# A gated recurrent update on three vector-engine instructions, with doubled states and the middle graphs written out

**Trace summary.** How to read it: one execution, slowest core, us unless ns; L and a number is a source line. 1 busy time by engine, 2 the same in 40 slices (tenths; PEclk the granted TensorE clock), 3 DMA queues, 4 the chain that set the end, 5 groups by cost and what they waited for, 6 DMA issues and landing times. The chain is left out here.

```text
span 520.6 us, 8596 instructions
## 1 busy us (share of the span) xinstructions
PE 466.6 (90%) x2547; PEld 378.1 (73%) x2547; DVE 453.5 (87%) x1045; ACT 358.4 (69%) x641; POOL 206.3 (40%) x212
## 2 busy tenths in 40 slices
PE   4799998989989898998989899898989999898665
PEld 3577676877878787687878778687877878776555
DVE  3768898998989999798989989799998989997854
ACT  3355665876769596676959677595967769585465
POOL 2124465363535335353533535353353536140400
PEclk9789999999999999999999999999999999999979
DMA  6520030301203020020303020030302000000001
GB/s 173 200 82 0 2 101 1 102 1 45 79 21 101 22 101 21 28 75 20 101 20 101 21 66 35 22 101 20 101 20 73 27 21 0 20 2 20 22 0 41
DMA packets 26736, 26.17 MB, mean 50 GB/s; under 512 B 840, under 2 KB 18512, under 8 KB 26704
## 3 DMA queue, kind: packets, MB, share of 16 engines
q1 hardware_dynamic: 26704, 25.83, 15.4%
HBM read 21.63 MB, written 4.19 MB: 50 GB/s over the span
## 5 line engine op out<-in xcount | busy, mean ns | idle before, releaser
L302 POOL TENSOR_TENSOR diff<-hT,gn 128x512 f32<-128x512 f32 x42 | 63.1, 1501 | 124.2 <-ACT gn L469 124.2
L1135 PE MATMUL X<-A_ring,nat_hi 128*128 128x512 f32 x192 | 79.8, 415 | 4.8 <-DVE A_ring L738 1.8
L1135 PE MATMUL X<-A_ring,nat_lo 128*128 128x512 f32 x192 | 77.1, 402 | 0.0
L874 DVE SCALAR_TENSOR_TENSOR prob<-e 128x512 f32<-128x512 f32 x64 | 63.3, 989 | 12.7 <-ACT e L493 12.7
L1253 PE MATMUL G<-hp,probT 128*128 128x128 f32 x512 | 67.5, 276 | 0.7 <-issue 0.7
L1253 PEld LDWEIGHTS G<-hp,probT 128*128 128x128 f32 x512 | 63.3, 192 | 2.2 <-issue 0.9
L492 ACT ACTIVATE e<-g,nb 128x512 f32<-128x512 f32 x64 | 46.6, 728 | 5.7 <-DVE nb L867 5.7
L1135 PEld LDWEIGHTS X<-A_ring,nat_hi 128*128 128x128 f32 x192 | 36.9, 192 | 14.6 <-DVE nat_lo L771 3.0
L419 ACT CAST hT_hi<-hT 128x512 fp32r<-128x512 f32 x27 | 16.8, 621 | 44.6 <-DVE hT L818 44.6
L469 ACT ACTIVATE gn<-npre,vecs 128x512 f32<-128x512 f32 x48 | 34.5, 719 | 18.5 <-DVE npre L796 18.5
L777 DVE TENSOR_TENSOR agg_lo<-X,agg_hi 128x512 fp32r<-128x512 f32 x48 | 32.9, 684 | 15.7 <-ACT agg_hi L431 15.7
(11 more groups left out here) (137 smaller groups left out, 1241.3 us busy)
## 6 DMA issues: line engine op xcount, KB each, us to landing
adj_raw<-in_adj SPq DMA_DIRECT2D x16, 1024.0 KB, 6.5
x_ring<-in_x SPq DMA_DIRECT2D x16, 256.0 KB, 2.8
out_x<-out_sb SPq DMA_DIRECT2D x16, 256.0 KB, 2.2
wih_in<-in_L_gnn_w_ih SPq DMA_DIRECT2D x1, 192.0 KB, 3.0
wl_in<-in_L_gnn_weight SPq DMA_DIRECT2D x1, 192.0 KB, 3.6
whh_in<-in_L_gnn_w_hh SPq DMA_DIRECT2D x1, 192.0 KB, 3.6
w_in<-in_L_gnn_W SPq DMA_DIRECT2D x1, 64.0 KB
vec_in<-in_L_gnn_b_ih SPq DMA_DIRECT2D x1, 1.5 KB
```

Of the source, the lines that this page charges most:

```text
L302: pool.tensor_tensor(diff[:], hT[s][:], gn[:], ALU.subtract).then_inc(diff_done, 1)
L874: dve.scalar_tensor_tensor(out=prob[:, c], in0=e1[:, c % 2], scalar=1.0, in1=e2[:, c % 2], op0=ALU.mult, op1=ALU.max, accum_out=psums[:, k ...
L1135: mm = pe.matmul(X[:], part[s][:, c], A_ring[:, (k - s) % RING, c], start=(c == 0 and part is nat_hi), stop=(c == C - 1 and part is nat_lo))
```

**Starting point.**

- median of 3 runs: 521.2 us (520.87 to 521.23)
- span of the profiled execution, from its first to its last instruction: 520.6 us
- PE busy: 466.6 us, 90%
- DVE busy: 453.5 us, 87%
- ACT busy: 358.4 us, 69%
- POOL busy: 206.3 us, 40%
- mean granted TensorE clock: 0.982 of full speed

**Task.**

```python
h = maximum(layernorm(x), 0)
A = (adj != 0)
for i in range(3):
    m = h @ weight[i]
    aggr = einsum('bst,bsd->btd', A, m)
    gi, gh = aggr @ w_ih.T + b_ih, h @ w_hh.T + b_hh
    r, z = sigmoid(i_r + h_r), sigmoid(i_z + h_z)
    n = tanh(i_n + r * h_n)
    h = (1 - z) * n + z * h
x = x + h
h = maximum(layernorm(x), 0) @ W.T
e = leaky_relu(h @ a1 [rows] + h @ a2 [columns], 0.2)
x = x + softmax(where(adj > 0, e, -9e15)) @ h
```

**Modification.** The states are kept doubled: the first normalization's scale is multiplied by two (a factor of 0.25 on the variance ahead of the power -1/2), the weights that meet a state are halved, and the residual halves the result. With H for the doubled state, the update becomes three instructions on DVE: `kept` = (tz + 1) * H, `fresh` = (tz - 1) * gn, and the new H = kept / 2 - fresh. POOL's `diff` goes, as does DVE's where DVE had it. `keep` does not read the candidate. The hardware loop goes: the twelve middle iterations are written out, with constant counts. A cut of the diff, in which the weight and scale edits stand once each:

```diff
-        def rolled(eng, full):
-            with eng.Fori(GB, B, RING) as start:
-                for k in range(RING):
-                    full(start + k, k)
+        def every_graph(full):
+            for i in range(GB, B):
+                full(i, i % RING)
...
-                    pool.tensor_scalar(ve1[:], mv1[:, :, 1], EPS, None, ALU.add).then_inc(eps1_done, 1)
+                    pool.tensor_scalar(ve1[:], mv1[:, :, 1], EPS, 0.25, ALU.add, ALU.mult).then_inc(eps1_done, 1)
...
-            def difference(i, k, s):
-                if on(i, s):
-                    if steps_before(i, s):
-                        pool.wait_ge(zd_done, before(i, s))
-                    pool.wait_ge(gn_done, through(i, s))
-                    pool.tensor_tensor(diff[:], hT[s][:], gn[:], ALU.subtract).then_inc(diff_done, 1)
...
-                        act.wait_ge(zd_done, before(i, s))
+                        act.wait_ge(fresh_done, before(i, s))
...
-                dve.tensor_copy(wlT[:], HN[:, 0:3 * D]).then_inc(wlT_done, 1)
+                dve.tensor_scalar(wlT[:], HN[:, 0:3 * D], 0.5, None, ALU.mult).then_inc(wlT_done, 1)
...
-                dve.tensor_copy(whT[:, 0:2 * D], Z[:, 0:2 * D])
-                dve.tensor_scalar(whT[:, 2 * D:], Z[:, 2 * D:3 * D], 0.5, None, ALU.mult).then_inc(whT_done, 1)
+                dve.tensor_scalar(whT[:, 0:2 * D], Z[:, 0:2 * D], 0.5, None, ALU.mult)
+                dve.tensor_scalar(whT[:, 2 * D:], Z[:, 2 * D:3 * D], 0.25, None, ALU.mult).then_inc(whT_done, 1)
...
-            def difference(i, k, s):
+            def keep(i, k, s):
                 if on(i, s):
-                    dve.wait_ge(gn_done, through(i, s))
-                    dve.tensor_tensor(diff[:], hT[s][:], gn[:], ALU.subtract).then_inc(diff_done, 1)
-
-            def weighted(i, k, s):
+                    if steps_before(i, s):
+                        dve.wait_ge(h_done, before(i, s))
+                    dve.wait_ge(tz_done, through(i, s))
+                    dve.scalar_tensor_tensor(out=kept[:], in0=tz[:], scalar=1.0, in1=hT[s][:], op0=ALU.add,
+                                             op1=ALU.mult).then_inc(kept_done, 1)
+
+            def renew(i, k, s):
                 if on(i, s):
                     dve.wait_ge(tz_done, through(i, s))
-                    dve.wait_ge(diff_done, through(i, s))
-                    dve.scalar_tensor_tensor(out=zd[:], in0=tz[:], scalar=1.0, in1=diff[:], op0=ALU.add,
-                                             op1=ALU.mult).then_inc(zd_done, 1)
+                    dve.wait_ge(gn_done, through(i, s))
+                    dve.scalar_tensor_tensor(out=fresh[:], in0=tz[:], scalar=-1.0, in1=gn[:], op0=ALU.add,
+                                             op1=ALU.mult).then_inc(fresh_done, 1)
...
-                    dve.wait_ge(zd_done, through(i, s))
-                    dve.scalar_tensor_tensor(out=hT[s + 1][:], in0=zd[:], scalar=0.5, in1=gn[:], op0=ALU.mult,
-                                             op1=ALU.add).then_inc(h_done, 1)
+                    dve.wait_ge(kept_done, through(i, s))
+                    dve.wait_ge(fresh_done, through(i, s))
+                    dve.scalar_tensor_tensor(out=hT[s + 1][:], in0=kept[:], scalar=0.5, in1=fresh[:], op0=ALU.mult,
+                                             op1=ALU.subtract).then_inc(h_done, 1)
...
-                    dve.tensor_tensor(x2[:, k % 2], x_ring[:, (k + 1) % RING], own[:].rearrange("p (c d) -> p c d", c=C),
-                                      ALU.add).then_inc(x2_done, 1)
+                    dve.scalar_tensor_tensor(out=x2[:, k % 2], in0=own[:].rearrange("p (c d) -> p c d", c=C), scalar=0.5,
+                                             in1=x_ring[:, (k + 1) % RING], op0=ALU.mult, op1=ALU.add).then_inc(x2_done, 1)
...
```

More of the change, by code:

```diff
@@ L122, in graph_block @@
         npre = sb("npre", [P, N])
-        diff = sb("diff", [P, N])
-        zd = sb("zd", [P, N])
+        kept = sb("kept", [P, N])
+        fresh = sb("fresh", [P, N])
         x2 = sb("x2", [P, 2, C, D])
@@ L175, in graph_block @@
         hnb_done, tr_done, tz_done, gn_done = (sem(n) for n in ("hnb_done", "tr_done", "tz_done", "gn_done"))
-        rv_done, npre_done, diff_done = sem("rv_done"), sem("npre_done"), sem("diff_done")
-        zd_done, h_done = sem("zd_done"), sem("h_done")
+        rv_done, npre_done, kept_done = sem("rv_done"), sem("npre_done"), sem("kept_done")
+        fresh_done, h_done = sem("fresh_done"), sem("h_done")
         hi_done = [sem(f"hi_done{s}") for s in range(LAYERS)]
@@ L245, in body @@
                     sp.dma_start(out_v[i - (GB + 1)], out_sb[:]).then_inc(stored, 16)
[L247 to L253, removed]
+            for i in range(ITERATIONS + 1):
                 body(i, i % RING)
@@ L330, in full @@
                 natural_low0(i, k)
-                difference(i, k, 2)
                 scale2(i, k)
@@ L334, in full @@
                 normed2(i, k)
-                difference(i, k, 1)
-                difference(i, k, 0)
                 state_low(i, k, 1)
@@ L343, in _ @@
             natural_low0(1, 1)
-            difference(1, 1, 1)
             state_low(1, 1, 2)
@@ L347, in _ @@
             state_low(1, 1, 1)
-            difference(2, 2, 2)
             natural_low0(2, 2)
-            difference(2, 2, 1)
             state_low(2, 2, 2)
@@ L353, in _ @@
             state_low(2, 2, 1)
-            difference(3, 3, 2)
             scale2(3, 3)
@@ L358, in _ @@
             normed2(3, 3)
-            difference(3, 3, 1)
             state_low(3, 3, 2)
             state_low(3, 3, 1)
-            rolled(pool, full)
-            difference(16, 0, 2)
+            every_graph(full)
             centre2(16, 0)
@@ L607, in _ @@
             values(3, 3)
-            rolled(act, full)
+            every_graph(full)
             own_candidate(16, 0, 2)
@@ L903, in full @@
                 before_tanh(i, k, 2)
+                keep(i, k, 2)
                 x2_stats(i, k)
@@ L907, in full @@
                 state_low(i, k, 0)
-                weighted(i, k, 2)
+                renew(i, k, 2)
                 reset(i, k, 1)
@@ L914, in full @@
                 mask(i, k)
-                weighted(i, k, 1)
+                keep(i, k, 1)
+                renew(i, k, 1)
                 new_state(i, k, 1)
@@ L921, in full @@
                 natural_low(i, k, 2)
-                weighted(i, k, 0)
+                keep(i, k, 0)
+                renew(i, k, 0)
                 new_state(i, k, 0)
@@ L944, in _ @@
             before_tanh(0, 0, 0)
-            difference(0, 0, 0)
-            weighted(0, 0, 0)
+            keep(0, 0, 0)
+            renew(0, 0, 0)
             new_state(0, 0, 0)
@@ L960, in _ @@
             neighbours_low(1, 1, 0)
-            weighted(1, 1, 1)
+            keep(1, 1, 1)
+            renew(1, 1, 1)
             new_state(1, 1, 1)
@@ L966, in _ @@
             natural_low(1, 1, 2)
-            difference(1, 1, 0)
             x_mean(2, 2)
-            weighted(1, 1, 0)
+            keep(1, 1, 0)
+            renew(1, 1, 0)
             new_state(1, 1, 0)
@@ L977, in _ @@
             neighbours_low(2, 2, 1)
-            weighted(2, 2, 2)
+            keep(2, 2, 2)
+            renew(2, 2, 2)
             natural_high0(2, 2)
@@ L984, in _ @@
             neighbours_low(2, 2, 0)
-            weighted(2, 2, 1)
+            keep(2, 2, 1)
+            renew(2, 2, 1)
             new_state(2, 2, 1)
@@ L991, in _ @@
             x_stats(3, 3)
-            difference(2, 2, 0)
-            weighted(2, 2, 0)
+            keep(2, 2, 0)
+            renew(2, 2, 0)
             new_state(2, 2, 0)
@@ L1006, in _ @@
             natural_high0(3, 3)
-            weighted(3, 3, 2)
+            keep(3, 3, 2)
+            renew(3, 3, 2)
             reset(3, 3, 1)
@@ L1013, in _ @@
             neighbours_low(3, 3, 0)
-            weighted(3, 3, 1)
+            keep(3, 3, 1)
+            renew(3, 3, 1)
             new_state(3, 3, 1)
@@ L1018, in _ @@
             natural_low(3, 3, 2)
-            difference(3, 3, 0)
-            weighted(3, 3, 0)
+            keep(3, 3, 0)
+            renew(3, 3, 0)
             new_state(3, 3, 0)
             state_high(3, 3, 1)
-            rolled(dve, full)
+            every_graph(full)
             scores(16, 0)
@@ L1037, in _ @@
             neighbours_low(16, 0, 1)
-            weighted(16, 0, 2)
+            keep(16, 0, 2)
+            renew(16, 0, 2)
             probabilities(16, 0, 2)
@@ L1044, in _ @@
             probabilities(16, 0, 3)
-            difference(16, 0, 1)
-            weighted(16, 0, 1)
+            keep(16, 0, 1)
+            renew(16, 0, 1)
             new_state(16, 0, 1)
@@ L1061, in _ @@
             probabilities(17, 1, 3)
-            difference(17, 1, 2)
-            weighted(17, 1, 2)
+            keep(17, 1, 2)
+            renew(17, 1, 2)
             new_state(17, 1, 2)
@@ L1377, in _ @@
             project(3, 3)
```

(2 more changed lines are left out.)

**Predicted.** A ring bounds each middle graph: 24.92 us set by DVE, 1.13 projection, 0.39 waiting, 3.46 back to DVE. Terms -12.8, -2.8, +1.8 and 0 gave -13.8, from 521.2 to 507.4 us; range 503 to 515.

**After the run.** New time over old: 0.9669, so faster.

The changed kernel takes 503.82 us (median of 4 runs, 503.65 to 504.07) beside 521.04 for the kernel before (4 runs, 520.64 to 521.23): 17.2 us less, a ratio of 0.9669 with a 95% interval of 0.9653 to 0.9685. The forecast was 507.4, with 503 to 515 around it. The span of the profiled execution is 502.1; the earlier trace rows come from one of 520.6.

A forecast was written before the change was run, and what follows sets the result against it.

The forecast's parts named there:

- The mechanism: In middle graphs hT_lo, mask and prob on DVE wait for POOL's 128x512 operation, ending 0.54 to 0.56 or 1.09 us later.
- DVE's stretch: From layer 2's agg_lo to the projection: two keeps +1.20, hT_lo -0.80, mask -1.08, together -0.68 us a graph.
- prob still once at about 1.45: In each middle graph one prob on DVE stays long, about 1.45 us, because h2n is still on POOL.
- PE's wait behind the projection: PE's 0.39 us wait for layer 2's hT_lo, after the projection in each middle graph, was to go.
- The jumps: The loop's two jumps back, in middle graphs taking 31.29 and 31.24 us, were to go: -2.8 us together.
- The register arithmetic ... nothing: Removing the loop's register arithmetic was to gain nothing, since it sits between rows already following at 0.60 us.
- the 1.07 forecast: Each of 12 middle graphs was to shorten by 1.07 us, to a period of 28.8.
- Before the loop: Nine steps ahead of the middle graphs: +1.8 us, the middle of bounds +5.4 and -1.8.
- After it: Three steps behind the middle graphs: 0 us, with bounds -1.4 and +1.2.
- The sum: Whole kernel: -12.8 for middle graphs, -2.8 jumps, +1.8 ahead of them, 0 behind, together -13.8 us.
- the time around the span: Outside the profiled span: 0.6 us, the runs' median 521.2 less the span 520.6, taken to stay the same.
- The rule on the number of operations: Advice to minimize DVE operations; by it alone keep is a plain loss of 1.20 us a graph.

The follow-up runs named there:

- the last version: Changed kernel, but in middle graphs POOL starts nat_lo after prob 1, layer 2's keep follows x2's statistics, and ACT makes h2n: 491.0 us, ratio 0.9429.

**Why the prediction was right, step by step.**

**The mechanism** was right, and is shown from both sides: rows grow when a POOL operation is put beside them and shrink when it is taken away, and the end follows POOL's by 0.54 to 0.56, for the mask by 1.08 to 1.10, in the middle graphs of every kernel here that still has such rows (the last version has none). The Trainium skill, "SBUF — State Buffer", section "SBUF: two separate sides", states it as a rule: DVE and GpSimd share a pair of ports. A DVE instruction in a two-port mode, or one with two SBUF inputs against a GpSimd one that reads SBUF, needs it; whoever starts first has it for the whole instruction, and the other fully blocks. The rows agree, with those numbers, and with agg_lo, one input in PSUM, at 0.68 beside x2c. The mask has one SBUF input, so by the page it would have to run in a two-port mode; no row here tells the mode.

**DVE's stretch**: forecast -0.68 a graph. It is 24.21 in the changed kernel (from agg_lo, 28.51 ahead of 262.68, to the projection at 258.38), 24.92 before: -0.71. hT_lo's slot fell by 0.83, the mask's by 1.08, and each keep took 0.60. A slot is the time from an instruction's start to the next one's. That the fourth prob stays long at 1.45 held as well. But "prob still once at about 1.45" was short by one: the first prob is held too, and the prediction did not see it. In its own graph, before the change, that prob ended at 250.32, 0.55 after POOL's nat_lo (249.77):

```profile
248.85 1.47 DVE L874 SCALAR_TENSOR_TENSOR prob<-e 128x512 f32<-128x512 f32 x1 [0.46 <-ACT e L493]
```

```profile
248.47 1.30 POOL L285 TENSOR_TENSOR nat_lo<-h,nat_hi 128x512 fp32r<-128x512 f32 x1 [2.98 <-DVE nat_hi L751]
```

It costs the sum nothing, because it stands there in both kernels; it is where the run with nat_lo later found its 0.56.

**PE's wait behind the projection** was the term that was mis-sized: forecast -0.39, measured 1.52 - 0.89 = -0.63. The eight matmuls of the projection are listed as 1.13 until the last one ends, but the next matmul starts before that end, and the 0.39 of idle time was counted from it. With 0.05 on the way back to DVE this graph is 1.39 shorter (29.90 to 28.51), the median one 1.36 (29.87 to 28.51), and not 1.07: over 12 graphs 16.3 in place of 12.8. Part of that belongs to the loop, which the next lines take up.

**The jumps**: forecast -2.8, which is what the profile gives for them as they stood. "The register arithmetic ... nothing" was wrong: with the old update the loop cost 0.25 in every graph, 0.15 of it in the wait just named (the run with the middle written out). With the loop gone first, the update brings 29.62 - 28.51 = 1.11 a graph, close to the 1.07 forecast. With the update first it brings 29.87 - 28.58 = 1.29, and taking out the loop only the last 0.07, because HN no longer waits for hT_lo: it starts 0.89 after the projection with the loop and without. So of the 0.29 a graph that the forecast was short, the loop has 0.07 or 0.25, by which part goes first. (In the rows at the end of the loop, shown ahead of the prediction, the count and the jump are the two of L197, not the last two.)

**Before the loop**: forecast +1.8. The first middle graph starts at 92.68 in both profiles: 0. Steps there did pay (keep and renew follow each other in graph 1 as forecast, and kept waits 2.9 us in all for tz), but with 91.1 to 94.0 among kernels of like code, and a granted clock of 0.94 there before and 0.96 after, this term can't be told from zero here. **After it** +0.5 for a forecast of 0: from the last middle graph's start to the end it took 96.5 before and 95.7 now, of which 1.36 are taken to be that graph's.

**The sum** by the profiled spans: -16.3 - 2.8 + 0 + 0.5 = -18.6, and 520.6 - 502.1 is 18.5. The runs show 17.2. The prediction took 0.6 us for the time around the span; in 15 later runs of the kernel before it was 1.8 to 2.0, once 2.9, and in the changed kernel 1.8. So the execution of 520.6 that the rows come from was probably longer than the median one, by about the 1.3 us that the two counts differ. Against its own span of 506.8 the forecast was 4.7 off, and 3.6 against the runs only because that 0.6 was too little by about 1.2. The measured time lies 0.8 inside the range's lower end. So the direction and its cause were foreseen, and that the number fell inside the range owes something to luck.

**The rule on the number of operations** (the Trainium skill, "VectorE: DVE Perf Modes", section "Rules for kernel authors") would by itself have had a loss. 42 DVE instructions more went with 17 us less. The kernel with diff on DVE has as many: it is 5.2 us under the written-out kernel with 42 fewer, and 6.4 above the changed one. Their count decided neither.

**What to carry to other kernels.**

When an instruction takes longer in one place than in another with the same shape, lay the other engines' rows beside it before costing it: here busy time hid a wait. Look for the constant distance between the two ends, and then ask of every instruction that is added or moved which row it pushes beside which POOL operation. And a cost that hides behind idle time has no fixed price: the jump was worth 2.8 us beside one update and 4.0 beside the other.

**What was not expected of the hardware.**

Two DVE instructions of 128x512 follow each other at 0.60, but at 0.77 to 0.80 where the second needs the first's result, as hT does fresh's (254.02, 254.80) and npre rv's. Between zd and hT it is 0.70 to 0.73; why was not tested. The Trainium skill, "VectorE: DVE Perf Modes", section "The DRAIN you can't avoid", reports eight copies that took as long with a semaphore after each as with one at the end. It does not say that each copy waited for the one before, as hT does here, so these rows need not differ from it. And the straight program loads more code, 21 packets on the instruction queue where there were 10, 0.34 MB for 0.16, with no idle time in the middle graphs that it shows in.
